# Two VectorE copies of the first attention stage written as maxima over an axis of one element

## The chip, the cores and the metric

The kernel runs on one core of a Trainium2 chip, in float32 throughout. The metric is the device time of one execution in microseconds (us): before the change a median of 424.22 us over three runs (422.55 to 424.89). Five engines work side by side and wait for each other by semaphores: TensorE (PE; its weight loads are shown as PEld), VectorE (DVE), ScalarE (ACT), GpSimd (POOL) and SyncE, which issues the DMAs (SP).

## The reference, cut to what matters

Two layers work on x of shape (8, 128, 128): eight batches, 128 tokens, 128 features. Each layer is a cross attention and a feed-forward part, each with a layer norm ahead of it and a residual.

```
x = x + L0_xattn(layernorm(x), ctx, ctx, ...)   # 16 heads of width 8, biases per head, mask
x = x + L0_ffn(layernorm(x), ...)               # 8 experts, the best two weighted
x = x + L1_xattn(layernorm(x), ctx, ctx, ...)
x = x + L1_ffn(layernorm(x), ...)               # 6 attention nodes of 8 heads, then a layer norm

# L0_xattn, the stage of the change, for each batch:
scores = q @ k.T * D ** -0.5 + attn_mask + spatial_bias + directional_bias   # (16, 128, 128)
probs  = softmax(scores)
out    = (probs @ v) @ Wo.T + bo
```

The change touches L0_xattn alone, at two places: the values v are laid out for the matmul with probs, and the reciprocals of the softmax's sums are laid out so that they can be turned and multiplied into the context.

## The kernel before, in words

The program of each engine is written out by hand, one block for each engine, with semaphores between them. There is no scheduler: the order in the source is the order in each engine's queue.

After a short preparation the first stage (the functions named `attn0`) runs in turns, numbered 0 to 10. In turn t VectorE, TensorE and ScalarE work on several batches at a time: `front` is batch t - 1, `back` is t - 2, `done` is t - 3, and VectorE and GpSimd also prepare batch t.

TensorE's turn: the scores of groups 0 and 1 of four heads of `front` (L543), the probabilities of `done` times its values (L568), the turning of `back`'s probabilities (L552, groups 0 and 1), the output projection of `done` (L579), scores of group 2, turning of groups 2 and 3, from turn 4 on six small matmuls that fold biases for the last layer (L529), the turning of `back`'s laid-out reciprocals (L591), scores of group 3. The next turn starts with L543 again, on masked keys of which VectorE makes heads 0 to 7 (L1155) and GpSimd heads 8 to 15 (L373).

VectorE's turn, in the order of its queue: for groups 0 and 1, scores plus bias and the row's maximum (L1118, four instructions of 128x128 a group, each with a read of its accumulator); the context of `done` times the turned reciprocals (L1129); the reciprocals of `back` (L1133); a copy of turned probabilities out of PSUM (L1108); **the copy of the reciprocals from `rden` to `rrow`, each repeated over eight columns (L1136)**; the new x of `done` (L1141); **the copy of the values of `front` into `v_spread` (L1148)**; L1118 for group 2; the masked keys of batch t (L1155, two inputs from SBUF, 1024 elements a partition); L1108 again; L1118 for group 3. In turn 8 the statistics of four batches for the next stage (L1209, L1213, L1215) follow. The two bold copies read SBUF and write SBUF; L1118, L1129 and L1141 have one input in PSUM and one in SBUF; L1108 reads PSUM.

GpSimd's turn: its masked keys of batch t (L373, which waits until TensorE has done all scores of batch t - 2), x plus output bias of an earlier batch (L399), a sum of mask and bias (L381), and that sum added to the loaded biases of batch t in two halves of eight heads (L387, twice 1024 elements a partition). All of these have two inputs in SBUF.

ScalarE's turn: sixteen exponentials (L900), two copies out of PSUM (L895) and the turned reciprocals (L920).

SyncE loads the biases of a batch (L314) into one of three buffers as soon as the exponentials of the batch three earlier are done. After turn 10 the second stage (experts and second cross attention) and the third (attention nodes) follow on the same engines; each needs the x of the one before.

Of the kernel before, what the change touches and what calls it, by code (L numbers as in the profile page):

```python
# [19 lines left out]
ALU = mybir.AluOpType  # L20
ACT = mybir.ActivationFunctionType
AX_X = mybir.AxisListType.X

NB = 8
T = 128
E = 128
H0, D0 = 16, 8
# [52 lines left out]
def xattn_ffn_kernel(nc, x_h, ctxT_h, fside_h, mask_h, wa_h, wb_h, wc_h, wd_h, cols_h, rows_h, out_h):  # L80
    ctx = ExitStack()
    with ctx:
        def sb(name, shape, dt=F32):
            return ctx.enter_context(nc.sbuf_tensor(name, shape, dt))
# [75 lines left out]
        qT_all, v_all = nodesT[:, 4, :, :], nodesT[:, 5, :, :]  # L160
        v_spread = sb("v_spread", [T, 2, 4 * VW0])
# [6 lines left out]
        rden = sb("rden", [T, 2, H0])  # L168
        probT = part(big_d, 0, H0, T)
        rrow = sb("rrow", [T, 2, E])  # L170
# [54 lines left out]
        s = {}  # L225
# [15 lines left out]
        def spread0(tile2):  # L241

            return tile2.rearrange("p (v x) -> p v x", x=VW0)[:, :, 0:128].rearrange(
                "p v (j u d) -> p v j u d", u=4, d=D0)[:, :, :, 0, :]
# [829 lines left out]
        def _(dve):  # L1074
# [27 lines left out]
            def attn0(t):  # L1102
                front, back, done = t.before(1), t.before(2), t.before(3)

                def turned(b, k):
                    dve.wait_ge(s["a_pT_ps"], 4 * b.n + k + 5)
                    dve.wait_ge(s["a_pv_ps"], b.n + 1)
                    dve.tensor_copy(probT[:, 4 * k:4 * k + 4, :].rearrange("p h t -> p (h t)"),  # L1108
                                    ps[:, 4, :]).then_inc(s["a_pT_dve"], 1)

                def neg_scores(b, k):

                    dve.wait_ge(s["a_s_ps"], 4 * b.n + k + 9)
                    if k % 2 == 0:
                        dve.wait_ge(s["a_bias"], 2 * b.n + k // 2 + 5)
                    dve.sem_inc(s["passed"], 1)
                    for h in range(4 * k, 4 * k + 4):
                        last = dve.tensor_tensor_reduce(  # L1118
                            fs[:, b.n % FS, h, :], ps[:, k, 128 * (h % 4):128 * (h % 4) + 128], fs[:, b.n % FS, h, :],
                            -2.0, 3.0e38, ALU.add, ALU.min, nmax[:, b.p, h:h + 1])  # L1120
                    last.then_inc(s["a_nmax"], 1)

                if front is not None:
                    neg_scores(front, 0)
                    neg_scores(front, 1)
                if done is not None:
                    dve.wait_ge(s["a_pv_ps"], done.n + 2)
                    dve.wait_ge(s["a_r"], done.n + 2)
                    dve.tensor_tensor(ctxn[:, done.p, :], ps[:, 7, 0:128], r_bc[:, done.p, :],  # L1129
                                      ALU.mult).then_inc(s["a_ctxn"], 1)  # L1130
                if back is not None:
                    dve.wait_ge(s["a_exp"], 4 * back.n + 4)
                    dve.reciprocal(rden[:, back.p, :], den[:, back.p, :]).then_inc(s["a_rden"], 1)  # L1133
                    turned(back, 0)
                    dve.wait_ge(s["a_rden"], back.n + 2)
                    dve.tensor_copy(rrow[:, back.p, :].rearrange("p (h d) -> p h d", d=D0),  # L1136
                                    rden[:, back.p, :].unsqueeze(2).to_broadcast([T, H0, D0])).then_inc(s["a_rrow"], 1)
                if done is not None:
                    dve.wait_ge(s["a_o_ps"], done.n + 1)
                    dve.wait_ge(s["a_xbo"], done.n + 1)  # L1140
                    dve.tensor_tensor(x_all[:, done.n, :], ps[:, 7, 128:256], xbo[:, done.p, :],  # L1141
                                      ALU.add).then_inc(s["a_x"], 1)
                if front is not None:

                    b = front
                    if b.reg is not None or b.off >= 1:
                        dve.wait_ge(s["a_pv_ps"], b.n)
                    dve.tensor_copy(spread0(v_spread[:, b.p, :]),  # L1148
                                    v_all[:, b.n, :].rearrange("p (j v d) -> p v j d", v=4, d=D0)).then_inc(s["a_vs"], 1)
                    neg_scores(front, 2)  # L1150
                if (b := t.before(0)) is not None:

                    dve.wait_ge(s["a_k"], 2)
                    dve.wait_ge(s["a_s_ps"], 4 * b.n + 4)
                    dve.tensor_tensor(km[:, b.p, 0:8, :],  # L1155
                                      kT_all[:, b.n, :].unsqueeze(1).to_broadcast([E, 8, T]),
                                      head0[:, 0:8].unsqueeze(2).to_broadcast([E, 8, T]),
                                      ALU.mult).then_inc(s["a_km_dve"], 1)
                if back is not None:
                    turned(back, 2)  # L1160
                if front is not None:
                    neg_scores(front, 3)
# [260 lines left out]
            def nodes(at):  # L1423
# [56 lines left out]
                if (b := to_finish(at, 8)) is not None:  # L1480
# [7 lines left out]
                                             in1=xb[:, b, :], op0=ALU.mult, op1=ALU.add).then_inc(s["e_out"], 1)  # L1488

            each_batch(attn0, 3, {NB: lambda: stats_experts(0),  # L1490
                                  NB + 1: lambda: (norm_experts(0), keys_values1((0, 1)), fold_scales()),
                                  NB + 2: lambda: (keys_values1((2, 3)), fold_outputs(), fold_biases())})
# [55 lines left out]
```

## Time and profile before

| | |
|---|---|
| median of three runs | 424.22 us |
| the profiled execution: its time | 426.15 us |
| the profiled execution: its span | 424.4 us |
| mean granted TensorE clock | 0.939 of full speed |
| busy share of the span: PE, DVE, ACT, POOL | 83%, 77%, 68%, 64% |
| L1148, eight instructions | 7.7 us, 211 to 2199 ns |
| L1136, eight instructions | 6.1 us, 216 to 1782 ns |
| L1155, eight instructions | 13.8 us, 1212 to 2709 ns |

The busy shares are averages over three stages with different limits; the first stage lies in the first quarter of the span, from about 23 to 114 us. There the profile is to be read turn by turn. An instruction's duration in these rows includes time in which it has started and is held up, so a group whose shortest and longest instruction of the same shape differ widely is a group that something holds up.

### The profile page before, as it was taken

How to read it: one execution, taken by the hardware profiler on the slowest of the kernel's cores; microseconds unless marked ns; L12 is line 12 of the kernel's file. 1: busy time of each engine (PE TensorE's matmuls, PEld its weight loads, DVE VectorE, ACT ScalarE, POOL GpSimd, SP SyncE). 2: the span in 40 equal slices, each digit the busy share in tenths (PEclk: the TensorE clock that was granted, in tenths of full speed). 3: DMA queues.
4: the chain of work that ended last, by engine and by line, in shares of the span. 5: the costliest groups of instructions: out<-in, count | busy, mean ns of one | idle time of the engine just before them, and what ended most of it. 6: DMA issues, size and time to landing. Idle time of an engine off the chain costs nothing.

```text
span 424.4 us, 10411 instructions
## 1 busy us (share of the span) xinstructions
PE 350.6 (83%) x3304; PEld 269.6 (64%) x3304; DVE 328.2 (77%) x1072; ACT 290.6 (68%) x1241; POOL 273.2 (64%) x229
## 2 busy tenths in 40 slices
PE   3558696978998787999856889999999999999871
PEld 1324363646897677888734567777777777777650
DVE  4779988897483697787766478888888888888975
ACT  2158786776416543555522699999999999999950
POOL 7958969540003767788762267777777777676763
PEclk9699997969999999999966889999999999999996
DMA  7906555500000000000000000000000000000000
GB/s 280 426 9 198 151 155 147 149 0 2 2 2 0 0 2 2 0 2 3 0 0 2 1 3 2 2 2 2 2 2 2 2 2 2 2 2 5 7 21 26
DMA packets 10902, 17.15 MB, mean 40 GB/s; under 512 B 736, under 2 KB 8032, under 8 KB 10720
## 3 DMA queue, kind: packets, MB, share of 16 engines
q1 hardware_dynamic: 10848, 16.49, 11.9%
q8 instruction: 27, 0.44, 0.4%
q14 instruction: 27, 0.22, 0.2%
HBM read 15.96 MB, written 0.52 MB: 39 GB/s over the span
## 4 chain that ended last, share of the span: by engine, by line
PE 38%; POOL 4%; issue 3%; DVE 3%; ACT 2%; DVEq 0%; POOLq 0%
PE ps L781 11%; PE ps L799 7%; PE ps L854 6%; PE ps L834 3%; PE ps L837 2%; PE ps L823 2%; PE ps L825 2%; POOL big_c L464 2%; ACT big_c L1048 1%; PE ps L836 1%; PE ps L661 1%; POOL rstd_a L482 1%; POOL big_a L424 1%; DVE big_c L1393 0%; PE ps L712 0%
## 5 line engine op out<-in xcount | busy, mean ns | idle before, releaser
L1048 ACT ACTIVATE big_c<-ps,nmax 128x128 f32<-128x128 f32 x384 | 137.0, 385 | 4.1 <-DVE nmax L1429 3.8
L464 POOL TENSOR_TENSOR big_c<-big_c,rden 128x1024 f32<-128x1024 f32 x48 | 91.1, 1898 | 28.8 <-DVE rden L1442 28.8
L1048 ACT ACTIVATION_READ_ACCUMULATOR big_c<-ps,nmax 128x1 f32 x384 | 85.9, 224 | 0.0
L1429 DVE TENSOR_REDUCE nmax<-ps 128x2 f32<-128x256 f32 x144 | 66.3, 489 | 2.1 <-PE ps L799 1.9
L900 ACT ACTIVATE big_c<-big_a,nmax 128x128 f32<-128x128 f32 x128 | 49.6, 390 | 16.0 <-DVE nmax L1118 15.6
L781 PE MATMUL ps<-ident,big_c 128*128 128x128 f32 x384 | 52.0, 279 | 5.9 <-ACT big_c L1048 1.7
L781 PEld LDWEIGHTS ps<-ident,big_c 128*128 128x128 f32 x384 | 41.8, 142 | 17.7 <-issue 14.9
L543 PE MATMUL ps<-big_b,nodesT 128*128 128x512 f32 x64 | 35.9, 676 | 15.5 <-DVE big_b L1155 15.5
L799 PE MATMUL ps<-big_b,big_a 32*128 32x256 f32 x384 | 34.5, 426 | 5.0 <-issue 2.3
L387 POOL TENSOR_TENSOR big_a<-big_a,am 128x1024 f32<-128x1024 f32 x16 | 37.4, 2364 | 0.6
L1118 DVE CUSTOM_DVE_ANT_0 big_a<-ps,big_a 128x128 f32<-128x128 f32 x128 | 29.0, 284 | 7.0 <-PE ps L543 7.0
L1457 DVE TENSOR_SCALAR nodesT<-ps,bias_out 128x128 f32<-128x128 f32 x48 | 16.8, 350 | 22.7 <-PE ps L837 21.0
L645 PE MATMUL ps<-nodesT,wb 128*128 128x128 f32 x256 | 32.6, 276 | 1.3 <-ACT big_c L943 1.3
L1449 DVE COPY big_d<-ps 128x512 f32<-128x512 f32 x48 | 32.6, 678 | 0.2 <-PE ps L781 0.2
L680 PE MATMUL ps<-wb,big_b 128*128 128x128 f32 x256 | 32.3, 275 | 0.0
L1060 ACT ACTIVATE big_d<-ps 128x512 f32<-128x512 f32 x48 | 29.2, 609 | 4.2 <-PE ps L781 4.2
L645 PEld LDWEIGHTS ps<-nodesT,wb 128*128 128x128 f32 x256 | 30.7, 193 | 1.5 <-ACT big_c L943 1.5
L854 PE MATMUL ps<-big_d,v 128*32 128x128 f32 x768 | 30.9, 279 | 0.5 <-DVE big_d L1449 0.4
L943 ACT ACTIVATE big_c<-ps 128x512 f32<-128x512 f32 x32 | 18.9, 589 | 17.2 <-PE ps L645 17.2
L680 PEld LDWEIGHTS ps<-wb,big_b 128*128 128x128 f32 x256 | 30.4, 192 | 0.0
L543 PEld LDWEIGHTS ps<-big_b,nodesT 128*128 128x128 f32 x64 | 11.6, 210 | 27.8 <-DVE big_b L1155 21.9
L854 PEld LDWEIGHTS ps<-big_d,v 128*32 128x32 f32 x768 | 18.1, 109 | 15.9 <-issue 14.9
(186 smaller groups left out, 831.5 us busy)
## 6 DMA issues: line engine op xcount, KB each, us to landing
big_a<-in_fside SPq DMA_DIRECT2D x16, 512.0 KB, 4.7
wd<-in_wd SPq DMA_DIRECT2D x6, 512.0 KB, 5.7
wb<-in_wb SPq DMA_DIRECT2D x1, 2052.0 KB, 14.9
x_all<-in_x SPq DMA_DIRECT2D x1, 512.0 KB, 3.5
ctxT<-in_ctxT SPq DMA_DIRECT2D x1, 512.0 KB, 4.4
rows<-in_rows SPq DMA_DIRECT2D x1, 512.0 KB, 5.9
out<-wb SPq DMA_DIRECT2D x8, 64.0 KB, 1.6
wa<-in_wa SPq DMA_DIRECT2D x1, 320.0 KB, 5.4
```

Source lines behind the costliest of these rows:

```text
L387: pool.tensor_tensor(heads, heads, am[:, b.p, :].unsqueeze(1).to_broadcast([T, 8, T]), ALU.add).then_inc(s["a_bias"], 1)
L464: pool.tensor_tensor(p3[:, i % 3, :, :], p3[:, i % 3, :, :], rden3[:, i % 2, :].unsqueeze(2).to_broadcast([T, H3, T]), ALU.mult).then_inc( ...
L543: pe.matmul(ps[:, k, :], qT_all[:, b.n, :], km[:, b.p, 4 * k:4 * k + 4, :], start=True, stop=True).then_inc(s["a_s_ps"], 1)
L645: last = pe.matmul(ps[:, k % 2, 128 * m:128 * m + 128], w1[:, 4 * k + m, :], xnT_b[:, b, :], start=True, stop=True)
L680: last = pe.matmul(ps[:, 4 + e // 4, 128 * (e % 4):128 * (e % 4) + 128], h2[:, b % 2, j, :], w2[:, j, :], start=(j % 2 == 0), stop=(j % 2 ...
L781: last = pe.transpose(ps[:, 2 * first_pair(i) + k, 128 * h:128 * h + 128], p3[:, i % 3, 4 * k + h, :], ident[:, :])
L799: pe.matmul(ps[:, bank, 0:256], qk[32 * j:32 * j + 32, b, 0, :], km3[32 * j:32 * j + 32, i % 3, :, :], start=True, stop=True).then_inc(s[" ...
L854: last = pe.matmul(ps[32 * j:32 * j + 32, 7, 0:128], v3[:, b, 128 * u + 32 * j:128 * u + 32 * j + 32], p3T[:, 2 * j + u, :], start=(u == 0 ...
L900: last = act.activation(prob[:, b.p, h, :], fs[:, b.n % FS, h, :], ACT.Exp, scale=-1.0, bias=nmax[:, b.p, h:h + 1], accum_out=den[:, b.p, ...
L1048: act.activation(p3[:, i % 3, 4 * k + h, :], ps[:, bank, col:col + 128], ACT.Exp, bias=nmax3[:, i % 2, 4 * k + h:4 * k + h + 1], accum_out ...
L1429: dve.tensor_reduce(nmax3[:, i % 2, 2 * first:2 * first + 2 * tiles].rearrange("p (j h) -> p j h", h=2), ps[:, bank:bank + tiles, 0:256].r ...
L1449: dve.tensor_copy(p3T[:, 0:4, :].rearrange("p h t -> p (h t)"), ps[:, 2 * first_pair(i), :]).then_inc(s["d_pT_dve"], 1)
```

## The change

Both copies become `tensor_reduce` with the operation max over a last axis of one element: the maximum of one number is that number, so the same values are written to the same places. Neither the order of instructions, nor a semaphore, nor a buffer differs; each engine has as many instructions as before. Lines behind the first edit are numbered higher in the changed kernel: L1136 becomes L1138, L1148 becomes L1151, L1155 becomes L1158.

```diff
                     dve.wait_ge(s["a_rden"], back.n + 2)
-                    dve.tensor_copy(rrow[:, back.p, :].rearrange("p (h d) -> p h d", d=D0),
-                                    rden[:, back.p, :].unsqueeze(2).to_broadcast([T, H0, D0])).then_inc(s["a_rrow"], 1)
+
+                    wide = rden[:, back.p, :].unsqueeze(2).to_broadcast([T, H0, D0])
+                    dve.tensor_reduce(rrow[:, back.p, :].rearrange("p (h d) -> p h d", d=D0), wide.unsqueeze(3),
+                                      AX_X, ALU.max).then_inc(s["a_rrow"], 1)
...
-                    dve.tensor_copy(spread0(v_spread[:, b.p, :]),
-                                    v_all[:, b.n, :].rearrange("p (j v d) -> p v j d", v=4, d=D0)).then_inc(s["a_vs"], 1)
+                    values = v_all[:, b.n, :].rearrange("p (j v d) -> p v j d", v=4, d=D0)
+                    dve.tensor_reduce(spread0(v_spread[:, b.p, :]), values.unsqueeze(4), AX_X,
+                                      ALU.max).then_inc(s["a_vs"], 1)
```

## Rows read from the trace of the kernel before

**Rows 1.** The wait view, 28 to 115 us: total us, times, longest.

```profile
PEld ps L543 <- DVE big_b L1155: 18.5, 7, 4.2
```

**Rows 2.** The two copies by line: ns min/median/max, first and last start.

```profile
L1148 DVE COPY v_spread<-nodesT x8: 211/219/2199, 28.5 to 97.4; 128x128 f32<-128x128 f32 x8
...
L1136 DVE COPY rrow<-rden x8: 216/530/1782, 36.1 to 106.3; 128x128 f32<-128x128 f32 x8
```

**Rows 3.** The timeline, VectorE, turn 5: start us, duration us.

```profile
63.53 1.32 DVE L1136 COPY rrow<-rden 128x128 f32<-128x128 f32 x1
...
64.98 2.20 DVE L1148 COPY v_spread<-nodesT 128x128 f32<-128x128 f32 x1
...
67.94 2.09 DVE L1155 TENSOR_TENSOR big_b<-nodesT,head 128x1024 f32<-128x1024 f32 x1
```

**Rows 4.** The timeline, GpSimd, turn 5 and the start of turn 6.

```profile
61.43 0.46 POOL L399 TENSOR_TENSOR xbo<-x_all,rows 128x128 f32<-128x128 f32 x1
61.85 0.46 POOL L381 TENSOR_TENSOR am<-half_am,pad_all 128x128 f32<-128x128 f32 x1
62.39 4.70 POOL L387 TENSOR_TENSOR big_a<-big_a,am 128x1024 f32<-128x1024 f32 x2
67.03 1.92 POOL L373 TENSOR_TENSOR big_b<-nodesT,head 128x1024 f32<-128x1024 f32 x1
68.89 1.45 POOL L399 TENSOR_TENSOR xbo<-x_all,rows 128x128 f32<-128x128 f32 x1
```

**Rows 5.** The timeline, TensorE, turn 5 and the start of turn 6.

```profile
59.30 1.98 PE L543 MATMUL ps<-big_b,nodesT 128*128 128x512 f32 x4
...
61.22 1.08 PE L568 MATMUL ps<-big_d,v_spread 128*32 128x128 f32 x32
...
63.38 1.02 PE L543 MATMUL ps<-big_b,nodesT 128*128 128x512 f32 x2
...
65.85 1.02 PE L543 MATMUL ps<-big_b,nodesT 128*128 128x512 f32 x2
70.08 3.78 PE L543 MATMUL ps<-big_b,nodesT 128*128 128x512 f32 x4 [3.21 <-DVE big_b L1155]
73.79 1.85 PE L568 MATMUL ps<-big_d,v_spread 128*32 128x128 f32 x32
```

**Rows 6.** TensorE by stretch: length, busy us, granted clock, DMA share, GB/s.

```profile
40.00:45.00 5.00, 5.00 (x49) 1.00 0.39 119
...
70.00:73.80 3.80, 3.72 (x6) 0.50 0.01 3
```

**Rows 7.** The timeline, all engines, turn 2 and the start of turn 3.

```profile
33.06 4.69 POOL L387 TENSOR_TENSOR big_a<-big_a,am 128x1024 f32<-128x1024 f32 x2
...
36.06 1.78 DVE L1136 COPY rrow<-rden 128x128 f32<-128x128 f32 x1
...
38.74 1.21 DVE L1155 TENSOR_TENSOR big_b<-nodesT,head 128x1024 f32<-128x1024 f32 x1
...
40.01 1.98 PE L543 MATMUL ps<-big_b,nodesT 128*128 128x512 f32 x4 [0.92 <-DVE big_b L1155]
...
41.67 0.45 POOL L399 TENSOR_TENSOR xbo<-x_all,rows 128x128 f32<-128x128 f32 x1
```

**Rows 8.** The timeline, VectorE, turns 7 and 8.

```profile
88.73 1.22 DVE L1155 TENSOR_TENSOR big_b<-nodesT,head 128x1024 f32<-128x1024 f32 x1
...
95.71 0.29 DVE L1129 TENSOR_TENSOR ctxn<-ps,r_bc 128x128 f32<-128x128 f32 x1 [0.81 <-PE ps L568]
```

**Rows 9.** The reduces of SBUF tiles by line: ns min/median/max, starts.

```profile
L1302 DVE TENSOR_REDUCE l<-big_a x8: 655/678/683, 149.6 to 229.0; 128x64 f32<-128x512 f32 x8
...
L1245 DVE TENSOR_REDUCE pad_all<-pad_all x2: 167/168/169, 117.7 to 152.1; 128x4 f32<-128x32 f32 x2
```

**Rows 10.** The timeline, GpSimd and VectorE, second stage.

```profile
148.72 2.22 POOL L424 TENSOR_TENSOR big_a<-q,kv_all 128x512 f32<-128x512 f32 x1 [1.38 <-DVE q L1330]
149.64 0.68 DVE L1302 TENSOR_REDUCE l<-big_a 128x64 f32<-128x512 f32 x1
```

## The prediction

> **What bounds the kernel now.** The wait view comes first, for the stage of the change. Its largest entry is TensorE waiting for VectorE's masked keys, L1155: 18.5 us in seven waits at its weight loads, up to 4.2 us in one, so TensorE is no bound of its own there [rows 1]. The rows by line come next, to see what makes L1155 late. The two copies stand ahead of it in the same queue; the same shape takes 211 to 2199 ns and 216 to 1782 ns [rows 2], so something holds them up.
>
> The timeline of turn 5 shows what. The copy L1148 starts at 64.98 and takes 2.20 us [rows 3]; GpSimd's second L387 ends at 67.09, 0.09 us before it [rows 4]. The copy L1136 starts at 63.53 and takes 1.32 us, to 64.85; the first half of L387 (half of 4.70 us from 62.39) ends at 64.74. Each copy is held up until GpSimd's instruction ends, and then gets in ahead of the next one. L1155 suffers the same: it starts at 67.94, and only when L373 (67.03 to 68.9) is over does it do its work, to 70.03; L399 behind it takes 1.45 us in place of 0.46, so GpSimd is held up by L1155 in its turn [rows 3, 4]. At 70.08 TensorE starts again after 3.21 us of idling; its clock is 0.50 of full speed to 73.8, the 1.2 GHz level, so four L543 take 3.78 us instead of 1.98 and L568 takes 1.85 instead of 1.08 [rows 5, 6]. Then the copies of turn 6 meet an idle GpSimd and are short, and turn 7 repeats turn 5.
>
> **The change, part by part.** Sixteen copies go, 7.7 + 6.1 = 13.8 us of VectorE by the table above, of which 16 x 0.22 us are their own work [rows 2]. Sixteen reduces come. No row shows a reduce with groups of one element. Two bounds: a reduce of 32 elements takes 168 ns, which is less than this work; a reduce of 512 elements into 64 groups takes 678 ns, and if all of that went by groups, 128 groups would cost 1.36 us [rows 9]. By elements it is (678 - 168) / 480 = 1.06 ns each, so 168 + 96 x 1.06 = 270 ns. I take 0.27 us, since both rows read and write SBUF as the new instructions do, and keep both ends.
>
> Are reduces held up by GpSimd? L1302, 512 elements out of SBUF, runs from 149.64 to 150.32 wholly inside GpSimd's L424 (148.72 to 150.94) and takes 0.68 us, its usual time; over eight of them the spread is 655 to 683 ns, where the copies' longest is eight to ten times their shortest [rows 2, 9, 10]. So I take it that they are not. The Trainium skill (SBUF — State Buffer, section "Who interferes with whom") states the same for trn2 without regard to shape; that covers the one-element groups, which no row here shows.
>
> The gain is not 13.8 us minus 16 x 0.27: L1155 is now held up by L387 in the copies' place. I walk the turns with durations from the rows, and let VectorE win at the end of each GpSimd instruction, as it does in the rows.
>
> Turn 2: L1136 at 36.06 takes 1.78 us [rows 7]. Two reduces of 0.27 and, behind them, the four L1118 of group 2 (from the end of L1148, 64.98 + 2.20, to L1155 at 67.94 it is 0.8 us [rows 3]; I take 0.85) make L1155 ready at 37.45 instead of 38.74. L387 ends at 33.06 + 4.69 = 37.75, and L1155 then needs 1.13 us, what it takes beyond the end of L373 in turn 5 (67.94 + 2.09 = 70.03, less 68.90). It ends at 38.88 instead of 39.95: 1.07 us gained.
>
> A later turn, counted from the end of the L1155 before it. GpSimd: L373 needs 1.72 us (41.67 minus 39.95, its start having been held up [rows 7]), L399 0.42, L381 0.54 and L387 4.66, start to start [rows 4]; so L387 ends at 7.34. VectorE: TensorE's turn 5 starts at 59.30, which puts the end of L1155 of turn 4 at 59.25 (70.08 lies as far behind 70.03). Scores of group 2 are done at 63.38 + 1.02 = 64.40, that is 5.15 after it [rows 5]; L1136 starts at 63.53, 4.28 after it, and between the copies 64.98 - 64.85 = 0.13 us pass [rows 3]. With two reduces VectorE is at 4.28 + 0.54 + 0.13 = 4.95, so the scores decide, and L1155 is ready at 5.15 + 0.85 = 6.0. It waits 1.34 us for L387, starts at 7.34 and ends at 8.47. TensorE: 59.30 to 66.87 is 7.57 us of work [rows 5], so it idles 0.9 us. Before 40.01 it idled 0.92 us and kept the full clock after it [rows 7, 6]; I take it that it keeps it here. GpSimd's L373 of the next turn needs TensorE's last scores, there at 7.6, before 8.47. The turn is 8.47 us: everything GpSimd does, and L1155, one after another.
>
> L1155 of turn 7 ends at 38.88 + 5 x 8.47 = 81.23 instead of 88.73 + 1.22 = 89.95 [rows 8]: 8.72 us gained. (Before, the five turns had (89.95 - 39.95) / 5 = 10.0 us each.) The loads of biases are issued behind exponentials, which get earlier with the turns, and no wait for a load stood among the waits of this stage. In turn 8 VectorE idled 0.81 us for L568 ahead of L1129 [rows 8]; L568 was late by the low clock after another long wait, so that idle time goes: 0.8 us. The three copies after GpSimd's last L387 were short already; they lose 3 x 0.05 = 0.15 us.
>
> Sum: 8.72 + 0.81 - 0.15 = 9.4 us. What follows waits for x of this stage, so it moves as a whole. The profiled execution took 426.15 us (span 424.4, 1.75 around it); it becomes 416.75. It lies 1.93 us above the median shown, so the median becomes **414.8 us**.
>
> What hides the reduces: L1155's wait of 1.34 us. VectorE reaches group 2 at 4.41 + 2r for a reduce of r us, L1155 at 5.26 + 2r; up to r = 1.04 us nothing is late, beyond that the turn grows by 2 us for each us.
>
> One rule speaks against the change. The rows give 0.22 us for an undisturbed copy and 0.27 for the reduce [rows 2, 9]. The Trainium skill (VectorE: DVE Perf Modes, sections "The perf-mode tier table" and "Rules for kernel authors") has float32 copies within SBUF at two elements a cycle and reduces at one, calls `tensor_reduce` the slowest op and advises to restructure; by its figures 64 cycles more, estimated 0.07 us each, so by the rule alone the sixteen would make the kernel 1.1 us slower. The rows agree on the price and show the wait that the rule leaves out.
>
> **The rivals.**
> 1. TensorE's clock still falls in every other turn, because it idles 0.9 us in each. For: it idled 3.21 us and fell. Against: 0.92 us did not do it. A turn at low clock is 7.57 + 1.80 + 0.77 = 10.14, the mean of two (10.14 + 8.47) / 2 = 9.3; gained (10.0 - 9.3) x 5 + 1.07 - 0.15 = 4.4: 419.8 us.
> 2. L1155 slips in before L387 and TensorE's 7.57 us set the turn. For: TensorE's turn ends only 0.9 us before L1155. Against: L1155 is ready 1.3 us before L387's end, and that repeats. 5 x 0.9 = 4.5 us more: 410.3 us.
> 3. The change does not do what it says: the reduces are held up as the copies are. For: L1155, no copy either, is held up. Against: L1302. 16 x 0.05 = 0.8 us more than before: 425.0 us.
> 4. Slower: a one-element group is dear, so that the reduces are late at L1155 in turns 3 to 7 and bare in turns 8 and 9. For: 128 results an instruction, where no row has over 64. Against: 64 results in 678 ns leave hardly more than 1 ns an element. At r = 1.36 the turn is 5.26 + 2.72 + 1.2 = 9.18 (an L1155 that meets nobody takes 1.2 [rows 7]); gained 5 x 0.82 + 1.07 + 0.81, lost 3 x 1.14: 2.6 us, 421.6. It gets slower than before from about r = 1.55; at 2.2, the longest copy now, the turn is 10.86, and 5 x 0.86 + 3 x 1.98 = 10.2 us are lost against 0.8 gained: some 434 us.
>
> **How the numbers follow.** Forecast 0.64 (its own range 411.5 to 418: the clock falls once, or turns between 8.0 and 8.9 us); rival 1 0.14; rival 2 0.09; rival 3 0.07; rival 4 0.06, a third of it slower than before. The range reaches to rival 2's edge and over rival 1: 410.5 to 420.5. A measurement here tells 0.5%, 2.1 us, from no change. Faster: forecast, both its neighbours and the part of rival 4 below 422.1: 0.88. Same: most of rival 3, some of rival 4: 0.08. Slower: 0.04.
>
> **What would show it.** Right: L1138 and L1151 at 0.25 to 0.3 us each with no spread, though L387 runs beside them; L1158 at 2.3 to 2.6 us in turns 3 to 7, its start early, its end at L387's end plus 1.1; L399 at 0.46 throughout and L373 lengthened; turns of 8.5 us; a granted clock of 1.00 from 40 to 90 us; L1129 of turn 8 near 86. Wrong: reduces that stretch with L387 (rival 3), or over 1 us each alone (rival 4); L543 at half clock in every second turn (rival 1); an L1158 of 1.2 us (rival 2); or a first stage that is 9.5 us shorter and a later one that gives it back.

## The result and the profile after

The changed kernel takes 418.28 us (median of six runs, 414.66 to 420.67), the kernel before on the same chip 424.07 (six runs, 419.75 to 427.01): ratio 0.9857, with a 95% interval of [0.9815, 0.9900] (brackets mean this below), about 6.1 us off by that ratio; the medians differ by 5.8. The prediction, 414.8 us, had 9.4 us off; the time lies inside its range. The profiled execution took 420.67 us, its span is 419.0.

The new instructions by line, in the changed kernel: ns min/median/max, first and last start.

```profile
L1138 DVE TENSOR_REDUCE rrow<-rden x8: 269/276/277, 38.6 to 98.9; 128x128 f32<-128x128 f32 x8
...
L1151 DVE TENSOR_REDUCE v_spread<-nodesT x8: 273/276/285, 29.3 to 90.1; 128x128 f32<-128x128 f32 x8
...
L1158 DVE TENSOR_TENSOR big_b<-nodesT,head x8: 1220/2219/2705, 25.0 to 82.1; 128x1024 f32<-128x1024 f32 x8
```

Where the copies went from 211 to 2199 ns [rows 2], the reduces have no spread. The masked keys (L1155, now L1158) are still long, as predicted.

The timeline of the changed kernel, GpSimd and VectorE, turn 5 and the start of turn 6: start us, duration us.

```profile
61.69 4.69 POOL L387 TENSOR_TENSOR big_a<-big_a,am 128x1024 f32<-128x1024 f32 x2
...
63.30 0.28 DVE L1138 TENSOR_REDUCE rrow<-rden 128x128 f32<-128x128 f32 x1
...
63.69 0.28 DVE L1151 TENSOR_REDUCE v_spread<-nodesT 128x128 f32<-128x128 f32 x1
...
65.24 2.22 DVE L1158 TENSOR_TENSOR big_b<-nodesT,head 128x1024 f32<-128x1024 f32 x1
...
66.79 2.42 POOL L373 TENSOR_TENSOR big_b<-nodesT,head 128x1024 f32<-128x1024 f32 x1 [0.42 <-PE ps L543]
...
69.18 0.45 POOL L399 TENSOR_TENSOR xbo<-x_all,rows 128x128 f32<-128x128 f32 x1
```

Both reduces lie inside the first half of L387 (61.69 to 64.04) and take their own time, where the copies took 1.32 and 2.20 us and reached to L387's end [rows 3, 4]. L1158 asks at 65.24 (its start in the profile), is held until L387 ends at 66.38, and is done 1.08 us later, at 67.46. L373 has to wait 0.42 us for TensorE's scores, starts at 66.79 behind it, and takes 2.42 us instead of the 1.90 of an L373 that meets nobody.

TensorE in the changed kernel, same place, timeline; in brackets idle time before it and what ended that.

```profile
67.51 1.98 PE L543 MATMUL ps<-big_b,nodesT 128*128 128x512 f32 x4 [0.87 <-DVE big_b L1158]
...
69.43 1.08 PE L568 MATMUL ps<-big_d,v_spread 128*32 128x128 f32 x32
```

Against [rows 5]: 0.87 us of idling in place of 3.21, L543 1.98 in place of 3.78, L568 1.08 in place of 1.85. TensorE by stretch (length, busy us, granted clock, DMA share, GB/s):

```profile
35.00:40.00 5.00, 5.00 (x16) 0.58 0.58 158
...
70.00:75.00 5.00, 5.00 (x49) 1.00 0.61 158
```

In 70 to 75 us the clock is 1.00, the 2.4 GHz level, where it was 0.50 before [rows 6]. But in 35 to 40 us, in turn 2, it is 0.58. That was not expected.

The waits between 28 and 115 us (total us, times, longest): TensorE still waits most for the masked keys, 14.5 us in place of 18.5 [rows 1].

```profile
PEld ps L543 <- DVE big_b L1158: 14.5, 7, 4.0
```

This table divides the span at ends of L1155 (or L1158), at the last L1129 and at the eighth x of the second stage. "Again" is a second profiled execution of the same kernel (experiments 5 and 1). An end is the sum of a printed start and duration, so these times and those of the turns below are good to 0.02 us.

| us | before | before again | changed | changed again |
|---|---|---|---|---|
| turns 0, 1 and what is ahead | 32.26 | 32.10 | 33.06 | 34.29 |
| turn 2 | 7.69 | 7.69 | 9.07 | 7.74 |
| turns 3 to 7 | 50.00 | 49.03 | 42.22 | 42.26 |
| turns 8 to 10 | 23.42 | 22.03 | 21.63 | 21.63 |
| second stage | 100.97 | 102.35 | 103.16 | 102.08 |
| the rest | 210.06 | 209.3 | 209.86 | 209.0 |
| span | 424.4 | 422.5 | 419.0 | 417.0 |

Turns 3 to 7 of the changed kernel take 8.43 to 8.46 us each, in both executions; before they took 9.0 to 10.8. All of the gain that repeats is there and in turns 8 to 10.

### The profile page after: what moved, and what is told of

It reads as the page before. It is cut to its first block, busy times and chain, and to the rows that moved or that the text cites. A ratio compares the mean times of both kernels' runs of the same rounds, so it can differ in the third digit from the quotient of the medians.

```text
span 419.0 us, 10411 instructions
## 1 busy us (share of the span) xinstructions
PE 351.0 (84%) x3304; PEld 272.6 (65%) x3304; DVE 322.2 (77%) x1072; ACT 289.7 (69%) x1241; POOL 273.3 (65%) x229
## 4 chain that ended last, share of the span: by engine, by line
PE 38%; POOL 4%; issue 3%; DVE 3%; ACT 2%; DVEq 0%; POOLq 0%
PE ps L781 11%; PE ps L799 7%; PE ps L854 6%; PE ps L834 3%; PE ps L837 2%; PE ps L823 2%; PE ps L825 2%; POOL big_c L464 2%; ACT big_c L1048 1%; PE ps L836 1%; PE ps L661 1%; POOL rstd_a L482 1%; POOL big_a L424 1%; DVE big_c L1396 0%; PE ps L749 0%
## 5 line engine op out<-in xcount | busy, mean ns | idle before, releaser
L900 ACT ACTIVATE big_c<-big_a,nmax 128x128 f32<-128x128 f32 x128 | 49.5, 389 | 11.5 <-DVE nmax L1118 11.4
L543 PE MATMUL ps<-big_b,nodesT 128*128 128x512 f32 x64 | 34.1, 643 | 10.4 <-DVE big_b L1158 10.4
L387 POOL TENSOR_TENSOR big_a<-big_a,am 128x1024 f32<-128x1024 f32 x16 | 37.4, 2363 | 0.8 <-DMA big_a<-in_fside 0.3
L680 PE MATMUL ps<-wb,big_b 128*128 128x128 f32 x256 | 34.4, 287 | 0.0
L1460 DVE TENSOR_SCALAR nodesT<-ps,bias_out 128x128 f32<-128x128 f32 x48 | 16.8, 350 | 22.7 <-PE ps L837 20.9
L680 PEld LDWEIGHTS ps<-wb,big_b 128*128 128x128 f32 x256 | 32.5, 203 | 0.0
L543 PEld LDWEIGHTS ps<-big_b,nodesT 128*128 128x128 f32 x64 | 11.3, 206 | 22.4 <-DVE big_b L1158 17.0
```

Of the source, the lines that this page charges most:

```text
L387: pool.tensor_tensor(heads, heads, am[:, b.p, :].unsqueeze(1).to_broadcast([T, 8, T]), ALU.add).then_inc(s["a_bias"], 1)
L543: pe.matmul(ps[:, k, :], qT_all[:, b.n, :], km[:, b.p, 4 * k:4 * k + 4, :], start=True, stop=True).then_inc(s["a_s_ps"], 1)
L680: last = pe.matmul(ps[:, 4 + e // 4, 128 * (e % 4):128 * (e % 4) + 128], h2[:, b % 2, j, :], w2[:, j, :], start=(j % 2 == 0), stop=(j % 2 ...
L900: last = act.activation(prob[:, b.p, h, :], fs[:, b.n % FS, h, :], ACT.Exp, scale=-1.0, bias=nmax[:, b.p, h:h + 1], accum_out=den[:, b.p, ...
```

## The experiments

The recorded expectations call it a ring that a turn is all that GpSimd does in it, and the masked keys, one after another. Theory: a copy is held up until an instruction of GpSimd ends, a reduce is not; the gain is the removed delay of L1155 and the low clock that followed TensorE's long idling, and it is smaller than forecast only because the sum leaned on one execution of before. Rivals: the clock alone makes the gain; only one of the two copies matters, or each brings its half; the reduces cost as much as their groups.

**1. The changed kernel again**, timed longer.

> The changed kernel once more, unchanged. The prediction had 9.4 us of gain; its median is 5.8 us below that of before. Theory (clock by chance): in its first trace TensorE had the low clock in turn 2 (L543 x4 at 33.11 took 3.78 us after 3.18 us of idling) and again at 140 to 160 us, neither of which the trace of before showed at those places; another execution need not show them. Expected: turns 3 to 7 at 8.44 us each again, to 0.05; turn 2, end of L1158 to end of L1158, either 9.1 (low clock) or near 6.6 (full clock); median 414 to 420 us, ratio 0.985 to the kernel before. Rival (systematic): turn 2 at 9.1 us and a clock of 0.83 from 140 to 160 us again, since the change shifts the phase of TensorE's idling in the same way each time.

417.56 us (414.78 to 419.28) against 425.24: ratio 0.9802 [0.9751, 0.9852], 8.4 us off by the ratio, 7.7 by the medians. Where the two intervals overlap, it is 6.3 to 7.8 us. Turns 3 to 7 repeat to 0.05 us (table above); turn 2 and the start do not. Turn 2 had the low clock again, but took 7.74 us, neither of the two values expected. The low clock of 140 to 160 us did not come back there (granted clock 1.00 in place of 0.83), but 130 to 140 us had one (0.83).

**2 and 3. One of the two edits alone.** Experiment 2 keeps the copy of the values, experiment 3 that of the reciprocals:

```diff
-                    dve.tensor_reduce(spread0(v_spread[:, b.p, :]), values.unsqueeze(4), AX_X, ALU.max)...
+                    dve.tensor_copy(spread0(v_spread[:, b.p, :]), v_all[:, b.n, :].rearrange(...))...
```
```diff
-                    dve.tensor_reduce(rrow[:, back.p, :]..., wide.unsqueeze(3), AX_X, ALU.max)...
+                    dve.tensor_copy(rrow[:, back.p, :]..., rden[:, back.p, :]...)...
```

> Only the reciprocals' copy is a reduce; the copy of the values stays. Theory (ring of GpSimd and L1155): the copy of values then stands 4.7 us behind the last L1155, before the first half of L387 ends at 5.0, so it slips in there, ends at 5.2, and L1155 is ready at 6.05, still ahead of L387's end at 7.34: turns of 8.4 to 8.5 us, nearly the whole gain, ratio about 0.986. Rival (each copy costs what it is held up): only the 4.3 us of holding of L1136 go, the copy of values keeps its 2.2 us in every second turn: ratio about 0.993 to 0.995, turns of 9.3 us on average.

> Only the values' copy is a reduce; the copy of the reciprocals stays. Theory (ring): the copy L1136 stands at 4.28 us, waits for the first half of L387 to 5.0, is over at 5.15, and L1155 is ready at about 6.3, ahead of 7.34: turns of 8.4 to 8.5 us, only turn 2 is some 1 us longer; ratio about 0.987. Rival (each copy costs what it is held up): 5.9 us of holding go, 4.3 stay: ratio about 0.991 to 0.993, turns above 9 us.

418.60 us, 0.9849 [0.9806, 0.9891], and 418.09 us, 0.9835 [0.9790, 0.9880]. Either edit alone brings the whole gain within the measurement. Experiment 2, GpSimd and VectorE in turn 5:

```profile
59.67 4.70 POOL L387 TENSOR_TENSOR big_a<-big_a,am 128x1024 f32<-128x1024 f32 x2
61.29 0.28 DVE L1138 TENSOR_REDUCE rrow<-rden 128x128 f32<-128x128 f32 x1
61.68 0.45 DVE L1150 COPY v_spread<-nodesT 128x128 f32<-128x128 f32 x1
...
63.23 2.23 DVE L1157 TENSOR_TENSOR big_b<-nodesT,head 128x1024 f32<-128x1024 f32 x1
```

Experiment 3, the same:

```profile
61.30 4.70 POOL L387 TENSOR_TENSOR big_a<-big_a,am 128x1024 f32<-128x1024 f32 x2
...
62.92 0.83 DVE L1136 COPY rrow<-rden 128x128 f32<-128x128 f32 x1
63.88 0.27 DVE L1149 TENSOR_REDUCE v_spread<-nodesT 128x128 f32<-128x128 f32 x1
...
64.91 2.18 DVE L1156 TENSOR_TENSOR big_b<-nodesT,head 128x1024 f32<-128x1024 f32 x1
```

The one copy left is held until the first half of L387 ends (59.67 + 2.35 = 62.02; 61.30 + 2.35 = 63.65). The masked keys behind it are still asked for before the second half ends, so they start at the same place, and the turn stays at 8.45 us. Two copies in one turn take two ends of L387 one after the other, and push the masked keys past GpSimd's next instruction; one alone does not, where it comes as early against L387 as here (experiment 12 has the other case). The costs of the two are not to be added.

**4. A lighter GpSimd.** The turn is thought to be everything GpSimd does, and L1158, one after another. So the changed kernel gets its two short GpSimd instructions of each turn (L399, L381) as one instruction over all batches each, ahead of turn 2:

```diff
-                    pool.tensor_tensor(am[:, b.p, :], half_am[:, :], pad_all[:, b.n, :], ALU.add)...
-                    pool.tensor_tensor(xbo[:, b.p, :], x_all[:, b.n, :], bo_row, ALU.add)...
+                if t.n == 2:
+                    pool.tensor_tensor(pad_all[:, 2:NB, :], pad_all[:, 2:NB, :], half_am..., ALU.add)...
+                    pool.tensor_tensor(x_all[:, :, :], x_all[:, :, :], bo_row..., ALU.add)...
```

L387 and VectorE's new x read these sums in their new places.

> The changed kernel with less work on GpSimd in each turn: x plus output bias for all batches and mask plus bias for batches 2 to 7 are each one instruction in GpSimd's idle time ahead of turn 2, so that from turn 2 on L399 and L381 are gone (0.42 + 0.54 us a turn, start to start). The same values are computed. Theory (ring): a turn is GpSimd's instructions and L1155 one after another, 8.44 us, so it falls by about 0.9 us to TensorE's own 7.57 us; 5 x 0.87 = 4.3 us off the changed kernel, near 414 us, ratio to before about 0.976; TensorE's wait for L1155 all but gone. Rival (VectorE's queue sets the turn): turns stay at 8.4 us and the time at that of the changed kernel, since no VectorE instruction goes.

414.49 us, 0.9745 [0.9697, 0.9793]. The turns fall from 8.44 to 7.5 and 7.9 in turn, mean 7.74 (7.57 expected). All engines but ScalarE, turns 4 and 5:

```profile
54.02 1.27 DVE L1164 TENSOR_TENSOR big_b<-nodesT,head 128x1024 f32<-128x1024 f32 x1
...
55.56 1.90 POOL L373 TENSOR_TENSOR big_b<-nodesT,head 128x1024 f32<-128x1024 f32 x1 [1.36 <-PE ps L549]
57.42 4.70 POOL L389 TENSOR_TENSOR big_a<-big_a,pad_all 128x1024 f32<-128x1024 f32 x2
...
61.52 1.69 DVE L1164 TENSOR_TENSOR big_b<-nodesT,head 128x1024 f32<-128x1024 f32 x1
...
63.26 1.98 PE L549 MATMUL ps<-big_b,nodesT 128*128 128x512 f32 x4 [0.34 <-DVE big_b L1164]
```

GpSimd now idles 1.36 us ahead of L373 for TensorE's scores, and TensorE idles only 0.34: the bound has passed to TensorE. That GpSimd's instructions are part of what held the turn at 8.44 is shown.

**5. The kernel before again**, one execution.

> The kernel before, unchanged, for a second trace of it. It tells what of the difference between the first two traces belongs to the execution and not to the change: end of the second L1155 (32.26 before, 33.06 and 34.29 in two traces of the change), turn 2 (7.69, against 9.07 and 7.74), second stage (100.97, against 103.16 and 102.08). Theory (chance): the second trace of before differs from the first at these places by 1 to 2 us, while turns 3 to 7 take 49 to 51 us again. Rival (systematic): the same three numbers to 0.3 us.

424.18 us. Its turns 3 to 7 take 10.28, 9.09, 10.76, 9.02 and 9.88 us, those of the first trace 10.29, 9.01, 10.78, 10.01 and 9.91: the same but for turn 6. TensorE at the starts of turns 4, 6 and 8:

```profile
50.14 3.21 PE L543 MATMUL ps<-big_b,nodesT 128*128 128x512 f32 x4 [3.35 <-DVE big_b L1155]
...
69.98 2.58 PE L543 MATMUL ps<-big_b,nodesT 128*128 128x512 f32 x4 [3.20 <-DVE big_b L1155]
...
88.88 3.38 PE L543 MATMUL ps<-big_b,nodesT 128*128 128x512 f32 x4 [2.30 <-DVE big_b L1155]
```

Of the three numbers expected to move, only the second stage did (102.35 against 100.97); the start and turn 2 came back to 0.2 us, against my theory. That they can move without the change, experiments 6 and 12 show (see the part on turn 2 below). After 3.20 us of idling L543 took 2.58 us here and 3.78 in the trace that the prediction used [rows 5]: the clock came back sooner. That trace had more of the low clock than this one. From turn 3 to turn 10 it lies 2.36 us above this one (73.42 against 71.06).

**6. The clock without the change.** In the kernel before, TensorE gets something to do while it waits at the starts of turns 4, 6 and 8, with a result that nobody reads:

```diff
+                if front is not None and front.n in (3, 5, 7):
+                    pe.wait_ge(s["a_nmax"], 4 * front.n + 1)
+                    for _ in range(8):
+                        pe.transpose(ps[:, 0, 0:128], ident[:, :], ident[:, :])
```

> The kernel before, with eight matmuls of 128x128 that nobody reads (1.04 us, as L552's eight) put into TensorE's long idle time at the start of turns 4, 6 and 8, so that it does not sit idle for 3.2 us there; what they write is overwritten by the scores. How much of the change's gain is the wait itself, and how much TensorE's clock? Theory: the waits for GpSimd stay (copies up to 2.2 us), but L543 x4 takes 1.98 us in turns 4, 6 and 8; turns 4 and 6 become some 7.6 to 8.0 us, turns 3, 5, 7 stay at 10.0 to 10.8: five turns some 46.5 us instead of 50.0 and 42.3; with turn 8 some 4 us off, ratio about 0.990. Rival (the clock is no part of it): the turns stay as they are, or the clock falls all the same: ratio 1.000.

424.84 us, 0.9993 [0.9961, 1.0025]. TensorE at the same three places:

```profile
51.80 1.98 PE L543 MATMUL ps<-big_b,nodesT 128*128 128x512 f32 x4 [2.54 <-DVE big_b L1159]
...
70.46 2.67 PE L543 MATMUL ps<-big_b,nodesT 128*128 128x512 f32 x4 [2.30 <-DVE big_b L1159]
...
89.36 1.98 PE L543 MATMUL ps<-big_b,nodesT 128*128 128x512 f32 x4 [1.43 <-DVE big_b L1159]
```

Two of the three low spells are gone, the one of turn 6 is not. Turns 2 to 10 take 77.3 us here, 78.8 and 81.1 in the two traces of before, 72.9 and 71.6 in those of the changed kernel. By these traces the two cured spells are worth 1.5 to 3.8 of the 5.8 to 9.5 us between the kernels. The timing shows none of it: my theory, 0.990, is missed, and the interval leaves at most 1.7 us. So the rival "the clock alone" falls for these two spells; how much a full cure would give stays open, since turn 6 was not cured. Experiment 12 comes back to it.

**7. The clock of turn 2 in the changed kernel**, by the same eight transposes at its start (`front.n in (1,)`).

> The changed kernel, with the same eight unread matmuls in TensorE's idle time at the start of turn 2 alone (3.18 us in all traces, after which L543 x4 took 3.0 to 3.8 us in four traces of the change and its halves, 1.98 in that of before). The prediction put turn 2 at 6.6 us; it was 7.74 to 9.07. Theory (the clock in turn 2 is what that step missed): L543 x4 takes 1.98 us and turn 2 takes 6.2 to 6.7 us; some 1 to 2 us off the changed kernel, within its noise. Rival: turn 2 stays at 7.7 us or more, since something else sets it.

418.31 us, 0.9807 [0.9763, 0.9851], no better than the changed kernel; turn 2 takes 8.43 us. All engines but ScalarE, turn 2:

```profile
33.45 1.98 PE L543 MATMUL ps<-big_b,nodesT 128*128 128x512 f32 x4 [0.44 <-DVE big_b L1162]
...
36.07 4.68 POOL L387 TENSOR_TENSOR big_a<-big_a,am 128x1024 f32<-128x1024 f32 x2
...
38.42 3.41 DVE L1162 TENSOR_TENSOR big_b<-nodesT,head 128x1024 f32<-128x1024 f32 x1
```

The clock is full (L543 1.98 us), but L387 starts 2.7 us after the end of the masked keys ahead of it (33.40), where in the trace of before it is 0.8 (33.06 [rows 7] against 32.26 in the table). L1162 asks at 38.42, just after the first half of L387 ended (36.07 + 2.34 = 38.41), and is held through the second, 3.41 us in all. The clock was not all that turn 2 lacked; my theory missed this.

**8. Lighter GpSimd, and GpSimd later at the start.** Ahead of turn 0 VectorE's eight instructions L1087 (the layer norm, out of SBUF into SBUF) lie beside GpSimd's first L387. Experiment 4's kernel gets one more wait:

```diff
                 if starts:
+                    pool.wait_ge(s["a_xn"], NB)
                     biases(cur)
```

> The lighter GpSimd turn of the experiment before, and GpSimd's first L387 behind VectorE's eight normalisations L1087, which also read and write SBUF with one input and take 332 to 2510 ns each, 8.84 us in all where eight undisturbed ones are 2.2 to 2.7. Theory (the same holding up): L1087 takes 0.27 to 0.33 us each, the second L1155 ends 3 to 5 us earlier than 32.3 to 34.3, and the whole is 2 to 4 us faster than the lighter turn alone, near 411 us, ratio 0.967. Rival (GpSimd's first L387 only comes later, and the scores of batch 0 wait for it): no gain over the lighter turn alone, 414.5 us.

409.67 us (408.78 to 412.0), 0.9621 [0.9585, 0.9656]: the fastest of all. The eight instructions in the changed kernel's timeline:

```profile
8.84 10.38 DVE L1087 TENSOR_SCALAR nodesT<-x_all,mv_a,rstd_a 128x128 f32<-128x128 f32 x8 [1.78 <-POOL rstd_a L359]
```

and in experiment 8's:

```profile
8.73 2.86 DVE L1094 TENSOR_SCALAR nodesT<-x_all,mv_a,rstd_a 128x128 f32<-128x128 f32 x8 [1.78 <-POOL rstd_a L359]
...
41.13 5.63 POOL L389 TENSOR_TENSOR big_a<-big_a,pad_all 128x1024 f32<-128x1024 f32 x2
41.63 2.93 DVE L1165 TENSOR_TENSOR big_b<-nodesT,head 128x1024 f32<-128x1024 f32 x1
```

10.38 us become 2.86, and the second L1165 ends 25.5 us into the span instead of 32 to 34. Some of it is given back: turns 3 and 4 take 11.63 and 9.78 us, because the two long GpSimd instructions of experiment 4 now lie in time in which GpSimd has work. Its L389 comes late, and L1165 asks 0.5 us after it has started.

**9. That wait alone**, in the changed kernel.

> The changed kernel with only one edit of the last experiment: GpSimd's first L387 waits until VectorE's eight normalisations L1087 are done. The lighter turn is left out, to see which of the two edits the last 4.8 us came from. Theory: L1087 takes 2.9 us for eight instead of 7 to 10, the second L1155 ends at 25 to 28 us instead of 32 to 34, turns 4 to 7 are 8.45 us each, and some 4 to 5 us come off the changed kernel: near 413 us, ratio 0.973. Rival: what is won ahead of turn 2 is lost in turns 2 and 3, where the biases of GpSimd or their loads are then awaited: 417 to 418 us.

413.38 us, 0.9698 [0.9645, 0.9751]. Turns 0 and 1 end at 25.3 us; turn 2 takes 10.75, so about 2 to 3 us are given back there; turns 3 to 7 take 8.44 each, as without the wait. So the effect is not one of reduces in place of copies alone: in these traces copies, this `tensor_scalar` and the masked keys were held up, all between SBUF and SBUF, and each was short where GpSimd stood still.

**10 and 11. More reduce work.** Behind each of the two reduces stands one more whose result nobody reads, of 384 elements into 48 groups (experiment 10) or of 1024 into 128 (experiment 11):

```diff
+                    dve.tensor_reduce(junk[:, 0, :], nodesT[:, 3:6, :, :]...[:, 0:384]..., AX_X, ALU.max)
```

> The changed kernel with one further reduce behind each of the two, of 384 elements into 48 groups that nobody reads, as if each of the two cost some 0.7 us: r = 0.28 plus about 0.45. The prediction put the free room at r = 1.04 us. Theory (hidden by L1155's wait for L387): L1158 starts 0.9 us later in each turn and is held up 0.9 us less (2.22 becomes 1.3 to 1.4), turns 3 to 7 stay at 8.44 to 8.5 us. Rival (VectorE's queue sets the turn): each turn 0.9 us longer, 9.3 us.

> The same with 1024 elements into 128 groups, as if each of the two cost some 1.5 us: beyond the free room. By the prediction's term a turn is 5.26 + 2r + 1.2, with r = 0.28 + 1.15 = 1.43: 9.3 us, 0.85 us more than 8.45, and L1158 meets nobody and takes 1.2 us. Rival (all of it hidden, since TensorE or GpSimd set the turn): 8.45 us; rival (none of it hidden): 8.45 + 2.3 = 10.7 us.

Experiment 10: 420.56 us in one run, turns 3 to 7 at 8.44 to 8.46 us. VectorE in turn 5:

```profile
62.11 0.28 DVE L1139 TENSOR_REDUCE rrow<-rden 128x128 f32<-128x128 f32 x1
62.30 0.54 DVE L1141 TENSOR_REDUCE junk<-nodesT 128x48 f32<-128x384 f32 x1
...
64.45 1.82 DVE L1161 TENSOR_TENSOR big_b<-nodesT,head 128x1024 f32<-128x1024 f32 x1
```

The masked keys (here L1161) wait 0.4 us less, where 0.9 was expected, and end where they did: 1.08 us more of VectorE in each turn cost nothing in turns 3 to 7. Most of the rest fell into 0.43 us in which VectorE, in turn 5 of the changed kernel, stood idle ahead of group 2 for TensorE's scores. Turns 8 to 10, without that cover, take 23.57 us in place of 21.63.

Experiment 11: 444.18 us in one run. VectorE, GpSimd and TensorE in a turn of it:

```profile
57.83 4.72 POOL L388 TENSOR_TENSOR big_a<-big_a,am 128x1024 f32<-128x1024 f32 x2
...
64.64 1.21 DVE L1155 TENSOR_REDUCE junk<-nodesT 128x128 f32<-128x1024 f32 x1
...
66.42 1.90 POOL L374 TENSOR_TENSOR big_b<-nodesT,head 128x1024 f32<-128x1024 f32 x1 [3.87 <-PE ps L544]
...
66.61 2.79 DVE L1161 TENSOR_TENSOR big_b<-nodesT,head 128x1024 f32<-128x1024 f32 x1
...
69.45 2.66 PE L544 MATMUL ps<-big_b,nodesT 128*128 128x512 f32 x4 [3.18 <-DVE big_b L1161]
```

Turns 3 to 6 take 12.3 to 13.5 us, where 9.3 were expected. L1161 asks at 66.61, 0.19 us after GpSimd's next instruction has started, and pays for all of it; TensorE idles 3.18 us and runs at the low clock (L544 2.66 us). The room is real, and this one point past it lies 3 to 4 us a turn above the forecast. Whether that is a step at the edge of the room or a steep slope, no run between the two tells.

**12. Copies with the lighter GpSimd** (experiment 4's edit on the kernel before).

> The copies again, with the lighter GpSimd turn. It tells whether the copies cost by when they meet L387. L387 then starts 0.96 us earlier in a turn, its first half ends near 4.2 us behind L1155, and the copy L1136 stands at 4.28: it just misses that end and waits for the second half, to 6.5. Theory: then the copy of values, 0.85 us of L1118 and 1.2 of L1155 follow unhindered: turns of about 9.0 us, total near 419 us, ratio 0.987, against 0.9745 with the reduces. Rival (the copies cost what L387 takes, whenever they meet it): turns as in the kernel before less 0.96, 9.0 on average but uneven, 10 and 8; or no cost, 7.7 us and 414.5.

420.63 us, 0.9890 [0.9852, 0.9927]; turns 3 to 7 take 8.80 us each (9.0 expected). GpSimd and VectorE in turn 5:

```profile
62.18 4.68 POOL L389 TENSOR_TENSOR big_a<-big_a,pad_all 128x1024 f32<-128x1024 f32 x2
64.74 2.21 DVE L1142 COPY rrow<-rden 128x128 f32<-128x128 f32 x1
...
67.07 0.21 DVE L1154 COPY v_spread<-nodesT 128x128 f32<-128x128 f32 x1
...
68.05 1.22 DVE L1161 TENSOR_TENSOR big_b<-nodesT,head 128x1024 f32<-128x1024 f32 x1
```

Here one copy, L1142, takes all the delay (2.21 us), in every turn. With the lighter GpSimd the reduces are worth 8.80 - 7.74 = 1.06 us a turn, and 6.1 us of the whole (420.63 against 414.49); the two timings are from different chips. That is about as much as the change brings without the lighter GpSimd. TensorE's granted clock is 1.00 from 40 to 100 us in both traces, so the 1.06 us a turn hold nothing of the clock. And one copy alone can cost this much, if it asks just after an end of L389: here 64.74, with the first half over at 64.52.

## Why the prediction was right, and what was mis-sized

**Right.** What is held up, and what is not: 269 to 285 ns for each reduce beside L387 (0.27 forecast), copies of 0.45 to 2.21 us wherever one met it in turns 3 to 7. The turn: 8.44 us against 8.47 (the sum's 4.66 us for L387 is 4.64 by [rows 4], which changes nothing). L1158 at 2.2 us in turns 3 to 7, a little under the 2.3 to 2.6 expected since it waits 1.14 us for L387 and not 1.34. L399 at 0.45, L373 at 2.4. The clock from 40 us on. That the reduces hide behind L1155's wait: experiment 10. That GpSimd's own work sets the turn: experiment 4.

**The rivals.** Rival 1: L543 takes 1.98 us in every turn from 3 to 8. Rival 2: L1158 never slips in ahead of L387. Rival 3: no spread in the reduces. Rival 4's dear groups: 276 ns an instruction.

**The step that failed is turn 2.** It was to bring 1.07 us, 6.62 us in place of 7.69. It took 9.07 and 7.74 us in the two traces of the changed kernel. In these two, L543 at its start runs at the low clock after 3.18 us of idling (3.78 and 3.02 us), which the traces of before went through at the full clock. TensorE in the trace of before, ahead of turn 2 and at its start:

```profile
25.43 3.70 PE L543 MATMUL ps<-big_b,nodesT 128*128 128x512 f32 x8 [2.55 <-DVE big_b L1155]
...
32.31 1.98 PE L543 MATMUL ps<-big_b,nodesT 128*128 128x512 f32 x4 [3.18 <-DVE big_b L1155]
```

The changed kernel's timeline, all engines, the same place and turn 2:

```profile
26.23 3.70 PE L543 MATMUL ps<-big_b,nodesT 128*128 128x512 f32 x8 [1.75 <-DVE big_b L1158]
...
33.11 3.78 PE L543 MATMUL ps<-big_b,nodesT 128*128 128x512 f32 x4 [3.18 <-DVE big_b L1158]
...
33.86 4.67 POOL L387 TENSOR_TENSOR big_a<-big_a,am 128x1024 f32<-128x1024 f32 x2
...
38.64 0.27 DVE L1138 TENSOR_REDUCE rrow<-rden 128x128 f32<-128x128 f32 x1
...
40.91 1.22 DVE L1158 TENSOR_TENSOR big_b<-nodesT,head 128x1024 f32<-128x1024 f32 x1
```

L1138 comes 5.6 us after the end of the masked keys ahead of it (33.06), where L1136 came 3.8 after (36.06 [rows 7] against 32.26); L387 is over at 38.53, long before L1158 asks. I had walked this turn with the TensorE of the trace of before. Experiment 7 shows that with the full clock it can still be missed, by 0.01 us at the end of a half of L387. The low clock there is not the change's doing: experiments 6 and 12 keep both copies and have it too (L543 3.44 and 3.78 us), and their turn 2 takes 7.75 and 9.08, as the changed kernel's 7.74 (L543 3.02) and 9.07 (3.78). So with the low clock the two edits bring nothing in turn 2. With the full clock they may: experiment 4, which has it, took 6.23, but with another GpSimd. No trace has the changed kernel with the full clock and L387 at its old place. One thing goes with the clock in all eleven traces that have these 3.18 us: ahead of the eight L543 before them TensorE had idled 2.55 to 2.85 us in the three that kept it, and 1.66 to 2.21 us in the eight others. That is some 3 us before the first edited instruction starts (29.28 us in the trace of the changed kernel), so the difference is older than the edits; why the clock falls stays open. L1129 of turn 8, forecast near 86 us, came at 88.82: the start is 0.8 us of the difference and turn 2 2.4, and from turn 3 on some 0.6 us came back.

**Mis-sized, in part by chance: what turns 3 to 8 took before.** 10.0 us a turn and 0.81 us in turn 8 came from one execution. Another had 49.03 us in place of 50.00 for turns 3 to 7, and turns 8 to 10 took 22.03 in place of 23.42. With the means of the two pairs of traces, turns 3 to 7 gave 49.5 - 42.2 = 7.3 us (forecast 10.0 x 5 - 8.47 x 5 = 7.65), turns 8 to 10 gave 22.7 - 21.6 = 1.1 (forecast 0.81 - 0.15), and turn 2 took 0.7 (forecast +1.07): 7.7 us together, against 9.4. The misses of turns 3 to 7 and of turns 8 to 10, 0.35 us too much and 0.45 too little, cancel by luck. So what is missing of the 9.4 is turn 2; that the sum leaned on one execution, as the theory of the experiments had it, is not the reason.

What else lies between 7.7 and the 6.1 of the first timing are the start (32.1 to 34.3 us) and the second stage (101.0 to 103.2 us), which move by about 2 us between executions. With reduces both can be as short as before: experiment 10's start took 32.15 us, experiment 3's second stage 100.95. The sign that I had named for a wrong prediction, a later stage that gives the gain back, stands in the first pair of traces (100.97 to 103.16) and not in the others, so I don't count it as an effect of the change.

**Wrong in form: rival 4's price.** It was 2 us of turn for each us of reduce past the room. At 0.28 + 1.21 = 1.49 us for each of the two places that rule gives 9.4 us a turn; experiment 11 measured 12.3 to 13.5. The rule left out that masked keys that come so late can meet GpSimd's next instruction and wait for all of it, and that TensorE's clock then falls.

## What to carry to other kernels

Look in the rows by line for a group of one shape with a wide spread, and then in the timeline for the instruction of the other engine that ends where the long ones do; an operation with the same result that has no spread there is worth a try even where its shortest time is longer. No run here tells what in a reduce keeps it from being held up, so test the operation you mean to use. Don't add up such delays: here each of two edits alone brought the gain of both, since a single copy's delay was hidden behind the wait of the masked keys, and experiment 12 shows that this hangs on when the copy asks. Before a forecast takes a time per turn from one trace, ask which of its terms hang on the clock, since these differ from one execution to the next.

## What was not expected of the hardware

- The clock after idling is not settled by the idle time. After 3.18 us of idling ahead of L543 of turn 2, two traces of before and experiment 4's have 1.98 us for the four L543 (full clock), eight others, with copies and without, 3.02 to 3.78. Gaps of 2.21, 2.30, 2.30 and 2.33 us ended below the full clock (experiments 8, 5, 6 and before), gaps of 2.16, 2.21, 2.45 and 2.54 us at it (experiments 7, 8, 9 and 6). Every gap of up to 1.65 us ahead of these four L543 kept it.
- An instruction of VectorE that GpSimd holds up got in ahead of GpSimd's next one where both were ready: the copy left in experiment 2 between the halves of L387 (over at 62.13, the second half not before 64.37), and L1158 in turn 3 of the changed kernel, which was over at 50.57, while L373, ready when L387 ended at 49.49, took 2.89 us in place of 1.90. In turns 4 to 6 L373 came 0.4 us later, with L1158 already at work.
- `tensor_scalar` between SBUF tiles is held up in the same way as a copy: eight of L1087 take 10.38 us beside GpSimd's first instructions (the changed kernel) and 2.86 us ahead of them (experiments 8 and 9).
